# Index planes by one constant mask, the gate's norm ahead of the scans, four index buffers, down units placed by transfers

### What is the reference?

```python
# ctx: (4, 512, 256); x: (4, 512, 512); z = layernorm(x); DI 512, state size 16, INTER 1376
xc = conv1d(in_proj(ctx)) + conv_b            # causal, depthwise, 4 taps
u = silu(xc)
dt_lo, Bm, Cm = split(x_proj(u))
delta = softplus(dt_proj(dt_lo) + dt_b)
for t in range(512):                          # state: (batch, 512, 16)
    state = state * exp(delta_t * -exp(A_log)) + (delta_t * u_t) * B_t
    y_t = sum_n(state * C_t)
x = x + (y + D * u) * silu(z)
h = layernorm(x)
gate, up = h @ lut[gate_idx].T, h @ lut[up_idx].T   # each weight is one of 16 values
x = x + (silu(gate) * up) @ lut[down_idx].T
```

### Which lines change?

All partitions use one constant mask for the planes; what the lower partitions had by a mask of their own and a factor in the table they now get by a bias inside the cast's exponential. Indices go through four buffers, not two. The gate's statistics move on VectorE to a place behind the planes of slot 1, and its norm on POOL to a place ahead of state 1. The multiply that makes the table moves from VectorE to POOL. A down unit is copied whole into `wd_units`, one 128x512 copy, and four transfers put its parts in place; before, two 64x512 copies did. The small vectors `dt_b` and `d_skip` are loaded as rows and turned on TensorE, and `a_log` is loaded ahead of them. On POOL the adding transfer of step 13 is issued behind the multiply of state 15, not ahead of it.

```diff
+    IDX_SLOTS = 4
     PASSES = 2 * PLANES
...
-            sb("beside_planes", [P, PLANES * KG * P - ST * HID], stack=decoding)
-            idx_in = sb("idx_in", [P, 2, KG * P], I32, stack=decoding)
+            wd_units = xg_sb[:].bitcast(F16).rearrange("p s (i h) -> p s i h", i=2)
+            idx_in = sb("idx_in", [P, IDX_SLOTS, KG * P], I32, stack=decoding)
...
             def load_idx(s):
-                if s >= 2:
-                    sp.wait_ge(S["idx_cast"], s - 1)
+                if s >= IDX_SLOTS:
+                    sp.wait_ge(S["idx_cast"], s - IDX_SLOTS + 1)
                 if s < NH:
                     w = width(s)
-                    sp.dma_start(idx_in[:, s % 2, 0:w], idx_gu[:, gu_col(s):gu_col(s) + w])\
-                        .then_inc(idx_loaded[s % 2], 16)
+                    sp.dma_start(idx_in[:, s % IDX_SLOTS, 0:w], idx_gu[:, gu_col(s):gu_col(s) + w])\
...
+                if g == 1:
+                    for s in range(4, IDX_SLOTS + 2):
+                        load_idx(s)
+            for s in range(SCAN_STEPS[DS - 2 * GRP], NS - IDX_SLOTS):
+                load_idx(s + IDX_SLOTS)
+
+            def place_down(j):
+                sp.wait_ge(S["unit_copied"], unit_no(NH + j + 1))
+                for i in range(2):
+                    for part in range(2):
+                        sp.dma_start(wd[i * HALF:(i + 1) * HALF, j, part, :],
+                                     wd_units[part * HALF:(part + 1) * HALF, j % 4, i, :])\
+                            .then_inc(wd_placed[j % 4], 16)
+
+            for j in range(JD - 2):
+                place_down(j)
...
+            pool.wait_ge(S["lut_step"], 15)
+            pool.tensor_tensor(table[:].rearrange("p q (two c) -> p (q two) c", two=2),
+                               stripe[:, 0:HALF].unsqueeze(1).broadcast_to([P, 2 * PASSES, HALF]),
+                               lut_parts[:].rearrange("p q two -> p (q two)").unsqueeze(2)
+                               .broadcast_to([P, 2 * PASSES, HALF]), ALU.mult).then_inc(S["table_ready"], 1)
+            pool.wait_ge(S["vec_ready"], 1)
...
+            pool.wait_ge(S["zstat"], ST + 3)
+            pool.wait_ge(S["half_ready"], 1)
+            pool.tensor_tensor(zsc[:, 2, :], zsc[:, 0, :], half[:], ALU.pow).then_inc(S["zpow"], 1)
+            pool.wait_ge(S["zpow"], 1)
+            pool.tensor_scalar(zsc[:, 3, :], zsc[:, 2, :], 0.5, 1.0, ALU.mult, ALU.mult).then_inc(S["zpow"], 1)
+            pool.wait_ge(S["zpow"], 2)
+            for st in range(ST):
+                pool.tensor_scalar(zn[:, st, :], xg_sb[:, st, 0:TO], zsc[:, 1, st:st + 1], zsc[:, 3, st:st + 1],
+                                   ALU.add, ALU.mult).then_inc(S["zn_ready"], 1)
...
             for n in range(1, DS):
-                if n == DS - 1:
+                state(n)
+                if n >= 2 and n != 3:
                     add(n - 2)
-                state(n)
-                if 2 <= n < DS - 1 and n != 3:
-                    add(n - 2)
-                if n == GATING - 1:
-                    norm_gate()
...
+            act.dma_start(neg_a[:], a_log.rearrange("(t p) n -> p t n", p=P)).then_inc(S["alog_loaded"], 16)
+            act.dma_start(vec_rows[0:ET, :], dt_b.rearrange("(t p) -> t p", p=P)).then_inc(S["vec_loaded"], 16)
+            act.dma_start(vec_rows[ET:2 * ET, :], d_skip.rearrange("(t p) -> t p", p=P)).then_inc(S["vec_loaded"], 16)
...
-                        r = slice(i * HALF, (i + 1) * HALF)
-                        act.copy(wd_hi[r, s - NH, :], bank[DEC_BANK[k % 3]][0:HALF, :])
-                        act.copy(wd_lo[r, s - NH, :], bank[DEC_BANK[k % 3]][HALF:P, :]).then_inc(S["unit_copied"], 1)
+                        j = s - NH
+                        if i == 0 and j == 0:
+                            act.wait_ge(S["zn_ready"], ST)
+                        if i == 0 and j >= 4:
+                            act.wait_ge(wd_placed[j % 4], 64 * (j // 4))
+                        act.copy(wd_units[:, j % 4, i, :], bank[DEC_BANK[k % 3]][:]).then_inc(S["unit_copied"], 1)
...
-                act.activation(idx_s[:, s % 2, 0:w], idx_in[:, s % 2, 0:w], ACT.Exp, scale=LN2)\
+                if s == 0:
+                    act.wait_ge(S["lut_step"], 10)
+                act.activation(idx_s[:, s % 2, 0:w], idx_in[:, s % IDX_SLOTS, 0:w], ACT.Exp,
+                               scale=LN2 * (1.0 + BELOW_HALF / 15.0), bias=code_bias[:, 0:1])\
...
+            act.wait_ge(S["vec_turned"], 1)
+            act.copy(vec[:, 1:3, :], bank[0][:, 0:2 * ET].rearrange("p (a t) -> p a t", t=ET)).then_inc(S["vec_ready"], 1)
+            act.wait_ge(S["alog_loaded"], 16)
...
+            dve.tensor_scalar(code_bias[:], below, LN2 / 8.0, -LN2 * BELOW_HALF, ALU.mult, ALU.add).then_inc(step, 1)
             for r in range(2):
                 rows_r = slice(r * HALF, (r + 1) * HALF)
-                dve.tensor_scalar(lut_sel[rows_r, :], twos[rows_r, :, r], side[rows_r, :], None, ALU.mult)\
-                    .then_inc(step, 1)
+                dve.tensor_scalar(lut_sel[rows_r, :], twos[rows_r, :, r], 8.0, None, ALU.mult).then_inc(step, 1)
...
-                    dve.tensor_scalar(plane[:, s % 2, q, 0:w], idx_s[:, s % 2, 0:w], abs(by), side_mask[:, 0:1],
+                    dve.tensor_scalar(plane[:, s % 2, q, 0:w], idx_s[:, s % 2, 0:w], abs(by), BIT,
...
             take(2)
-            dve.wait_ge(step, 16)
-            dve.tensor_tensor(table[:].rearrange("p q (two c) -> p (q two) c", two=2),
-                              stripe[:, 0:HALF].unsqueeze(1).broadcast_to([P, 2 * PASSES, HALF]),
-                              lut_parts[:].rearrange("p q two -> p (q two)").unsqueeze(2)
-                              .broadcast_to([P, 2 * PASSES, HALF]), ALU.mult).then_inc(S["table_ready"], 1)
             planes(0, 0, 2)
             take(3)
             planes(0, 2, PLANES)
             planes(1)
...
+            dve.wait_ge(S["xg_loaded"], 16)
+            for st in range(ST):
+                dve.bn_stats(stats[:, st, :], xg_sb[:, st, :]).then_inc(S["zstat"], 1)
+            dve.wait_ge(S["zstat"], ST)
+            for st in range(ST):
+                m = dve.bn_aggr(mv[:, st, :], stats[:, st, :])
+            m.then_inc(S["zstat"], 1)
+            dve.wait_ge(S["zstat"], ST + 1)
+            dve.tensor_scalar(zsc[:, 0, :], mv[:, :, 1], EPS, None, ALU.add).then_inc(S["zstat"], 1)
+            dve.tensor_scalar(zsc[:, 1, :], mv[:, :, 0], -1.0, None, ALU.mult).then_inc(S["zstat"], 1)
...
-                if n == 0:
-                    gate_stats()
...
+            pe.wait_ge(S["vec_loaded"], 32)
+            pe.transpose(bank[0][:, 0:2 * ET], vec_rows[:], ident[0:2 * ET, 0:2 * ET]).then_inc(S["vec_turned"], 1)
```

More of the change, by code:

```diff
@@ L69, in mamba_ffn @@
     LN2 = math.log(2.0)
+    BIT = 0x2020
+    BELOW_HALF = 5e-5
     def rows(j):
@@ L110, in mamba_ffn @@
         vec = sb("vec", [P, 3, ET])
+        vec_rows = sb("vec_rows", [2 * ET, P])
         halves = sb("halves", [P, 2 * ET + 1])
@@ L123, in mamba_ffn @@
         table = sb("table", [P, PASSES, P], F16)
-        side = sb("side", [P, 1])
-        side_mask = sb("side_mask", [P, 1], U16)
+        code_bias = sb("code_bias", [P, 1])
         lut_i = sb("lut_i", [P, 2], I32)
@@ L185, in mamba_ffn @@
         h_lo = sb("h_lo", [P, JT, TO], F16)
-        names = """warm_ready cw_loaded cb_loaded vec_loaded consts_loaded lut_loaded xg_loaded proj_loaded
+        names = """alog_loaded vec_turned vec_ready warm_ready cw_loaded cb_loaded vec_loaded consts_loaded lut_loaded xg_loaded proj_loaded
             x_loaded
@@ L196, in mamba_ffn @@
         S = {name: sem(name) for name in names}
-        idx_loaded = [sem(f"idx_loaded{i}") for i in range(2)]
+        idx_loaded = [sem(f"idx_loaded{i}") for i in range(IDX_SLOTS)]
         in_loaded = [sem(f"in_loaded{k}") for k in range(KM)]
@@ L200, in mamba_ffn @@
         b_loaded = [sem(f"b_loaded{i}") for i in range(2)]
+        wd_placed = [sem(f"wd_placed{i}") for i in range(4)]
         block = ctx.enter_context(nc.Block())
@@ L229, in idx_count @@
         def idx_count(s):
-            return sum(16 if t < NH else 32 for t in range(s % 2, s + 1, 2))
+            return sum(16 if t < NH else 32 for t in range(s % IDX_SLOTS, s + 1, IDX_SLOTS))
         def decay_bank(n, et):
@@ L238, in load_idx @@
             def load_idx(s):
-                if s >= 2:
-                    sp.wait_ge(S["idx_cast"], s - 1)
+                if s >= IDX_SLOTS:
+                    sp.wait_ge(S["idx_cast"], s - IDX_SLOTS + 1)
                 if s < NH:
                     w = width(s)
-                    sp.dma_start(idx_in[:, s % 2, 0:w], idx_gu[:, gu_col(s):gu_col(s) + w])\
-                        .then_inc(idx_loaded[s % 2], 16)
+                    sp.dma_start(idx_in[:, s % IDX_SLOTS, 0:w], idx_gu[:, gu_col(s):gu_col(s) + w])\
+                        .then_inc(idx_loaded[s % IDX_SLOTS], 16)
                 else:
@@ L247, in load_idx @@
```

(61 more changed lines are left out.)

### What did one profiled run look like?

How to read it: one execution, slowest core, us unless ns; L and a number is a source line. 1 busy time by engine, 2 the same in 40 slices (tenths; PEclk the granted TensorE clock), 3 DMA queues, 4 the chain that set the end, 5 groups by cost and what they waited for, 6 DMA issues and landing times. The chain is left out here.

```text
span 236.1 us, 3168 instructions; the slowest of 8 cores (230.2 to 236.1 us)
## 1 busy us (share of the span) xinstructions
PE 207.8 (88%) x1088; PEld 115.0 (49%) x1088; DVE 203.2 (86%) x331; ACT 177.1 (75%) x288; POOL 100.6 (43%) x59
## 2 busy tenths in 40 slices
PE   7999999659994999799979975999288999999994
PEld 2442355315452354345434642344134887777861
DVE  0799699997969979999899969948999999999922
ACT  2257989817969689998997969799968788976210
POOL 0300052967585539855787648544420110111100
PEclk9999979859999799999999997699869999999999
DMA  6578323393998578989697998942000000000002
GB/s 121 117 228 299 77 110 90 99 235 69 170 297 205 127 160 240 225 179 264 169 264 159 215 211 189 178 92 89 0 0 3 1 0 4 0 3 0 0 0 89
DMA packets 13263, 29.38 MB, mean 124 GB/s; under 512 B 4384, under 2 KB 4768, under 8 KB 13248
## 3 DMA queue, kind: packets, MB, share of 16 engines
q1 hardware_dynamic: 8304, 21.40, 30.8%
q0 software_dynamic: 2016, 7.60, 18.3%
q10 hardware_dynamic: 2928, 0.19, 1.1%
HBM read 22.60 MB, written 0.56 MB: 98 GB/s over the span
## 5 line engine op out<-in xcount | busy, mean ns | idle before, releaser
L861 PE MATMUL bank<-plane,table 128*128 128x512 fp8e4 (+1 forms) x432 | 101.4, 394 | 3.5 <-DVE plane L639 3.1
L323 POOL TENSOR_TENSOR h<-du,b_rows 128x2048 f32<-128x2048 f32 x15 | 69.0, 4601 | 40.5 <-DVE plane L639 26.9
L705 DVE TENSOR_TENSOR_SCAN h<-bank,h 128x512 f32<-128x512 f32 x64 | 73.8, 1203 | 12.1 <-ACT bank L426 12.1
L861 PEld LDWEIGHTS bank<-plane,table 128*128 128x128 f16 x432 | 43.6, 102 | 55.5 <-issue 10.8
L639 DVE TENSOR_SCALAR plane<-idx_s,side_mask 128x1024 uint16<-128x1024 uint16 (+1 forms) x108 | 48.8, 517 | 1.0 <-ACT idx_s L417 0.8
L426 ACT ACTIVATE bank<-delta,neg_a 128x512 f32<-128x512 f32 x64 | 41.6, 687 | 1.0 <-DVE h L705 1.0
L976 PE MATMUL bank<-xt_lo,w_gu 128*128 128x256 f16 (+1 forms) x176 | 38.6, 273 | 0.6 <-DVE xt_lo L824 0.6
L976 PE MATMUL bank<-xt_hi,w_gu 128*128 128x256 f16 (+1 forms) x176 | 38.6, 273 | 0.3
L405 ACT CAST w_gu<-bank 128x512 f16<-128x512 f32 (+1 forms) x44 | 24.2, 583 | 13.6 <-PE bank L861 13.6
L933 PE MATMUL bank<-consts,h 128*128 128x128 f32 x128 | 22.0, 294 | 14.1 <-DVE h L705 12.0
L528 ACT ACTIVATE pair<-bit,lut_s,lut_d 128x512 f32<-128x512 int16 x42 | 30.7, 804 | 0.0
(11 more groups left out here) (109 smaller groups left out, 184.0 us busy)
## 6 DMA issues: line engine op xcount, KB each, us to landing
idx_in<-in_idx_gu SPq DMA_DIRECT2D x20, 512.0 KB, 5.2
b_rows<-b_scratch SPq DMA_DIRECT2D x7, 512.0 KB, 6.6
acc_d<-y_part POOLq DMA_DIRECT2D x7, 512.0 KB, 6.3
z_t<-y_part POOLq DMA_DIRECT2D x6, 512.0 KB, 7.3
idx_in<-in_idx_dn SPq DMA_DIRECT2D x10, 256.0 KB, 6.4
xg_sb<-in_x_gate SPq DMA_DIRECT2D x1, 1024.0 KB, 11.4
idx_d<-in_idx_dn POOLq DMA_DIRECT2D x1, 768.0 KB, 9.8
idx_in<-in_idx_gu SPq DMA_DIRECT2D x2, 384.0 KB, 7.0
```

The source lines that it names most:

```text
L323: pool.tensor_tensor(h[:, n % HSLOTS], du[:], b_rows[:, g % 2, n % GRP:n % GRP + 1, :].to_broadcast([P, ET, L]), ALU.mult).then_inc(S["db_ ...
L705: dve.tensor_tensor_scan(h[:, n % HSLOTS, et, :], decay_bank(n, et)[:], h[:, n % HSLOTS, et, :], 0.0, ALU.mult, ALU.add).then_inc(S["scan_ ...
L861: m = pe.matmul(bank[DEC_BANK[k % 3]][:, 0:w], table[:, b * PLANES + q, :], both[:, :, b], start=(q == 0 and b == 0), stop=(q == PLANES - ...
```

### What were the times without the change?

| what | before |
|---|---|
| median of 3 runs, us | 239.91 (238.09 to 240.32) |
| profiled execution, its own time, us | 237.94 |
| span of its slowest core, us | 236.1 (cores: 230.2 to 236.1) |
| busy: PE, DVE, ACT, POOL, us | 207.8, 203.2, 177.1, 100.6 |
| DVE scans (L705) | 73.8 us busy, 12.1 us idle before them, until ACT |
| DVE planes (L639) | 48.8 us busy, mean 517 ns |
| ACT casts of indices (L417) | 28.4 us busy, 2.8 us idle before them, until DMA |
| PE decode (L861) | 101.4 us busy |

### What was predicted before the run?

VectorE was taken to pace the scans, with TensorE's last 55 us untouched. Terms 2 + 3.4 + 2 + 1 = 8.4 us take 239.9 to 231.5 us; predicted 231.8 us, range 228 to 236.5.

### Faster or slower?

Faster: a run takes 3.4% less time than it did.

The changed kernel takes 229.91 us (median of 4 runs, 229.30 to 231.95) where the kernel before took 239.00 us beside it (4 runs, 237.10 to 240.32). The ratio is 0.9655, with a 95% interval of 0.954 to 0.977: 9.1 us less by the medians, and 3.5% faster by the ratio. The profiled execution took 229.36 us, its slowest core (core 1) 227.6 us. The first two groups of experiments ran on a second chip, on which both kernels are slower (before: 242.8 and 241.5 us) and the changed kernel came out at 0.973; the last one ran on a third.

The account below looks back on a forecast made before the run.

Parts of the forecast that it names:

- the gate: Scan stage: moving the gate's statistics ahead of the du products gives 2 us net, its norm ahead of state 1 3.4 us.
- the down units: ScalarE, late scan stage: twenty half-height copies become ten full ones, about 5.8 us off ScalarE, counted as 2 us gain.
- The front: Ahead of the scans: table off VectorE and vector loads by rows, together worth about 0.5 us.
- the mask's zero: VectorE's planes: the constant mask gains zero, since an uncontended plane operation at 0.42 us is already short.
- the statistics: Gate's statistics, 3.1 us with aggregates and two small operations, leave VectorE's full queue for a 1.99 us wait; 2 us net.
- a collision: POOL's 4.51 us multiply for state 2 met eight VectorE planes, 6.80 us against 3.42 us later; moving the norm returns 3.4 us.
- VectorE alone paces the scan stage: First to last scan, 32 to 167 us: VectorE almost never idle but for 12.1 us of waits on ScalarE's decays.
- the forecast's counter-case: TensorE takes over as pace; early index loads and the gate's transfer hold back b_rows; 241 us, no chance of its own.
- Deeper index buffers: ScalarE's index loads: deeper buffers remove 2.8 us of its waits, worth perhaps 0.5 us.

### Why was the prediction right, and where its steps missed?

The forecast was 231.8 us, from 239.9 us, a gain of 8.1 us; the measured gain is 9.1 us (239.0 to 229.9 us), or 7.5 us by the mean of the cores. Direction and size hold. The two largest terms, the gate and the down units, were right in mechanism. The front came out the other way than forecast, the reason given for the mask's zero was wrong, and the total is close in part because a gain that wasn't forecast makes up for the front. Below, the scan stage is the time from the start of the first scan to the start of the last, 130.2 us before and 118.9 us after in the mean of the cores; the front lies ahead of it. The kernels with one part put back or taken alone ran on a second chip, where the whole change makes the cores 7.2 us faster in the mean.

**The main cause: the gate's statistics and norm moved out of the scans.** They were forecast at 2 us for the statistics plus 3.4 us for a collision. Before, POOL's norm delayed the multiply of state 2, so it lay over VectorE's planes: eight took 6.80 us. With the gate alone moved they take 3.25 us, and 2.85 us with the constant mask too. Moving the gate alone in the kernel before made its cores 3.7 us faster in the mean, half of the 7.2 us, and shortened the scan stage to 124.8 us, from 130.2 us on the first chip, or 129.4 to 130.6 us on the second by an estimate from the spans of its cores; putting it back in the changed kernel lengthened the stage by 4.6 us (119.8 to 124.4) and left 3.0 of the 7.2 us. The mechanism was right; the term of 5.4 us was too large, as 3.7 to 4.2 us came of it by the mean of the cores. What it missed is that POOL's norm now delays state 1 instead, whose multiply meets the four planes of step 0: they take 3.3 to 3.5 us and not 1.7 us on seven of eight cores with the gate alone moved, and 3.4 us on three of eight in the changed kernel. How much is due to the statistics and how much to the norm rests on these rows; they weren't moved apart. The Trainium skill, GPSIMD Engine Reference, Specifications, says that GpSimd shares its SBUF interfaces with VectorE and contends with its instructions in a two-port mode or with two SBUF inputs; the trace agrees as to the contention, 6.80 us against 3.42 us for the same eight operations.

**The down units held.** Ten full copies in place of twenty half ones were forecast to give 2 us. With the twenty put back the scan stage was 3.8 us longer, since ScalarE sets the decays' time in the last four steps: waits of 2.30 and 1.13 us instead of 0.33 us and none. Of that 1.3 us is given back behind the scans: there POOL's merge ends last, and VectorE waits 2.24 us for it on the core shown. Net 2.5 us by the stages, 1.5 us by the mean of the cores; the totals of the two kernels (ratios 0.967 and 0.973 with overlapping intervals) don't resolve it.

**The constant mask was put at zero, on a wrong ground.** The forecast argued that a plane operation of 0.42 us was already short. It isn't at its floor: with a constant it takes 0.35 us, four in 1.41 us (changed, core 1) and not in 1.65 us (before, core 6):

```profile
37.10 1.65 DVE L639 TENSOR_SCALAR plane<-idx_s,side_mask 128x1024 uint16<-128x1024 uint16 x4
```

```profile
54.62 1.41 DVE L668 TENSOR_SCALAR plane<-idx_s 128x1024 uint16<-128x1024 uint16 x4
```

The 108 of them make VectorE 6 us less busy. The time still is not shorter: with the mask from a tile and the cast without bias the scan stage is 119.9 us, with constant and bias 119.8 us. Taken one by one in the changed kernel, the constant is worth 1.6 us (121.4 to 119.8) and the cast's bias costs 1.4 us (118.4 to 119.8), both hardly more than the 1 us by which the same kernel's stage differs between chips. VectorE spends most of what the constant saves waiting for ScalarE's decays: these waits are 5.1 us with the tile and 9.1 us with the constant. In the kernel before, the constant alone gave the stage nothing (131.4 for 130.2 us). So the outcome "zero" was right and the reason was not. The step behind it, that VectorE alone paces the scan stage, is half true: it paces where POOL holds it up, and close behind it stands ScalarE.

The price of the bias is in the rows: a cast of 128x1024 went from 1067 to 1166 ns, 99 ns more.

```profile
L417 ACT ACTIVATE idx_s<-idx_in 128x1024 uint16<-128x1024 int32 x25 | 26.7, 1067 | 2.8 <-DMA idx_in<-in_idx_dn 1.9 <-DMA idx_in<-in_idx_gu 0.9
```

```profile
L442 ACT ACTIVATE idx_s<-idx_in,code_bias 128x1024 uint16<-128x1024 int32 x25 | 29.2, 1166 | 0.4 <-DMA idx_in<-in_idx_gu 0.4
```

The Trainium skill, ScalarE: Activation LUTs, What ACT_TABLE_LOAD costs, puts each 128x1 operand read through a pointer at about 93 ns; the trace agrees.

**The front was forecast to gain 0.5 us and lost 1.9 us** (first scan at 32.4 us before, 34.4 us after). The failed step is "the table off VectorE and the row-wise vector loads about 0.5 us in front". The loss stands on half the cores: there the first scan starts at 36.0 us, on the other half at 32.8 us, near its place before. The table's multiply on POOL held up VectorE's first convolution operation (1.76 us for 0.55 us on core 1), and on that half VectorE waits 1.3 to 2.1 us for the transfer of B's rows. On core 1 that transfer was issued 2.5 us later than before (27.4 us for 24.9 us), and its rows could be used 6.1 us after that, where before it was 4.1 us. With the table back on VectorE the operation took 0.55 us but the first scan started only 0.4 us sooner (34.0 us, on a third chip), with the wait still there on four cores. The statistics in front are not the cause: with them put back the front is 34.3 us, and with the gate moved alone 32.9 us. Earlier index loads remain the suspect, as the forecast's counter-case had it, but this wasn't tried alone and stays open.

**Deeper index buffers** were to give 0.5 us; ScalarE's waits on loads fell from 2.8 to 0.4 us. What is left of the stage's 11.2 us after the gate (4.6 to 5.4), the down units (3.8) and the planes' part (0) is 2 to 3 us, for the buffers and the rest together; they weren't parted. That surplus over the forecast's 0.5 us made up for most of the 2.4 us by which the front came out worse. So the closeness of the total is in part luck.

### What carries over to other kernels?

Look at which operations of GpSimd lie beside VectorE's fast single-source operations: one delayed multiply cost 3.4 us here, and moving a small norm and its statistics out of the way was half of the gain. Then look at what the moved work delays in its new place: here it cost up to 1.8 us of that again. Taking busy time off the fullest engine is worth only what the next one leaves: with the cast's bias paid for it, 6 us less on VectorE moved nothing while ScalarE's decays stood right behind, and 6 us of copies taken off ScalarE shortened the stage by 3.8 us. Compare stages and not totals when a variant computes other numbers.

### What did the runs show of the hardware that I had not expected?

- A VectorE mask operation on 128x1024 16-bit elements takes 0.35 us with the mask as a constant and 0.41 us with it read from a 128x1 tile: 60 ns each.
- The granted clock of TensorE went with the numbers: on the second chip the FFN had stretches of 11 us and more at 0.81 of 2.4 GHz with the real weights, in all five kernels that decode them, and 1.00 throughout in the three that decode other weights. The rest behind the scans took 75.5 us in the changed kernel and 72.1 us without the bias. On the first chip the real weights ran at 1.00 there, on the third at 0.81 in stretches on four cores and at 1.00 on the other four.
- A POOL multiply that starts 0.43 us before a VectorE operation of 0.55 us stretched it to 1.76 us: it ended 0.29 us after POOL's own 1.90 us.
